# Product network on one core: pair products of the embeddings (a Gram matrix per batch) in place of 256 projections that are squared and summed

## The chip, the core and the metric

The kernel runs on one core of one Trainium2 chip. The metric is the device time of one execution in microseconds (us). The engines are named as in the profile: PE (matrix products; PEld is its loading of weights), DVE (vector), ACT (scalar), POOL (GpSimd, which also issues the gathers), SP (issues DMAs).

## The reference

For each of 2048 batches, 26 indices pick one row of 64 floats each from 26 tables. From these rows `emb` (26 x 64) come a linear part and, for each of 256 outputs, the length of a projection of the rows:

```python
emb = tables[jnp.arange(N_FEAT)[None, :], inputs]
flat = emb.reshape(B, N_FEAT * EMBED)
lz = flat @ lin_w + lin_b
delta = jnp.einsum('bfe,of->boe', emb, inner_w)
lp = jnp.sqrt(jnp.sum(delta * delta, axis=-1))
prod_out = jnp.concatenate([lz, lp], axis=1)
h = jax.nn.relu(prod_out @ w1 + b1)
return jax.nn.sigmoid(h @ w2 + b2)
```

`inner_w` is 256 x 26, `lin_w` 1664 x 256, `w1` 512 x 32 and `w2` 32 x 1, all fp32. The square of a length can also be written with the 26 x 26 dot products of the rows of one batch: the sum over f and g of `inner_w[o,f] * inner_w[o,g] * <emb_f, emb_g>`.

## The kernel before

Batches are taken in 16 tiles of 128. A setup folds `lin_w` with the first half of `w1` once (L323, L334), so that a tile's linear part gives 32 numbers directly. Then each tile passes through these steps:

- **Gather** (POOL, L261): 26 indirect DMAs, each of 128 rows of 256 bytes, one for each feature, into one of two buffers `emb`. POOL waits for the indices (`staged`) and until PE has turned the tile that used the buffer before.
- **Turn** (PE, L350): 16 transposes, so that features come to lie on partitions. ACT keeps the upper part of each value (`emb_hi`, L438), DVE the rest (`emb_lo`, L577): every product is made from such parts in a fast format.
- **Lay out anew** (SP, L187): 16 DMAs of 208 KB copy the parts into `emb_parts`, four copies deep.
- **Project** (PE, L370): 16 steps of two products of 512 columns give `delta`; ACT squares each step (L452), DVE sums the squares (L540, L560).
- **Linear part** (PE, L378): 64 products, four after each step.
- **Head**: ACT takes the root (L458), PE multiplies by the second half of `w1` (L385), DVE applies relu (L565), PE multiplies by `w2` (L391). After the last tile ACT applies the sigmoid (L485) and SP stores the result (L241).

The order is written out by hand: while a tile is projected, the next one is turned, and the head of the tile before is made, at fixed steps (`Plan`). Tiles 2 to 13 run in hardware loops; the others are written out. In the last two tiles POOL also sums some squares and issues some of the copies.

Of the kernel before, what the change touches and what calls it, by code (L numbers as in the profile page):

```python
# [4 lines left out]

Plan = namedtuple("Plan", "turn low root lp relu y keep_y")


def product_network_kernel(
# [20 lines left out]

    fp32 = mybir.dt.float32
    fp32r = mybir.dt.float32r
# [4 lines left out]
    AX_X = mybir.AxisListType.X  # L41
# [4 lines left out]
    HID = w1.shape[1]  # L46
    P = 128
    TILES = B // P
    Q = 4
    EG = E // Q  # L50
    R = F * Q
    PARTS = 4
    K = PARTS * F
    OH = O // P
    BANK = 512
    GRP = BANK // P
    GRPS = EG // GRP
    STEP_COLS = 2 * BANK
    STEP_E = 2 * GRP
    RUN = E // 2 // STEP_E  # L60
    STEPS = 2 * OH * RUN
    SUM_STEPS = 2
    SUMS = STEPS // SUM_STEPS
    PARTIAL = SUMS // OH
    LAST = TILES // 2 - 1
    GATHER = 16 * F
    REGROUP = 16 * PARTS

    USUAL = Plan(turn=8, low=4, root=6, lp=10, relu=5, y=13, keep_y=7)
    BUT_LAST = Plan(turn=11, low=4, root=6, lp=10, relu=5, y=13, keep_y=7)
    FINAL = Plan(turn=None, low=None, root=6, lp=8, relu=5, y=14, keep_y=7)

    table_rows = tables.rearrange("f v e -> (f v) e")
    idx_dram = r_inputs.rearrange("(p t) f -> p (t f)", p=P)
    out_dram = out.rearrange("(p t) o -> p (t o)", p=P)


    lin_dram = lin_w.rearrange("(r g) o -> r g o", g=EG)

    ctx = ExitStack()
    with ctx:
# [5 lines left out]


        idx_raw = sb("idx_raw", [P, TILES * F], i32)
        idx_lim = sb("idx_lim", [P, TILES * F])
        idx_neg = sb("idx_neg", [P, TILES * F])
        idx_pos = sb("idx_pos", [P, TILES * F])
        idx_row = sb("idx_row", [P, TILES, F], u32)
        feat_row = sb("feat_row", [P, TILES * F], i32)
        idx_stage = sb("idx_stage", [P, 2, F], u32)
        emb = [sb(f"emb{s}", [P, F, E]) for s in range(2)]
        emb_hi = [sb(f"emb_hi{s}", [R, P, EG], fp32r) for s in range(2)]  # L100
        emb_lo = [sb(f"emb_lo{s}", [R, P, EG], fp32r) for s in range(2)]
        emb_parts = [sb(f"emb_parts{s}", [K, Q, P, EG], fp32r) for s in range(2)]
        squares = sb("squares", [P, STEPS, STEP_COLS])
        part_sum = sb("part_sum", [P, OH, PARTIAL, P])
        sq_sum = sb("sq_sum", [P, OH, P])
        lp = sb("lp", [P, 2, OH, P])
        hid = sb("hid", [HID + 1, 2, P])
        y_all = sb("y_all", [P, TILES - 1])
        y_sig = sb("y_sig", [P, TILES])
        ident = sb("ident", [P, P])  # L110
        inner_sb = sb("inner_sb", [P, OH, F])
        inner_parts = sb("inner_parts", [P, OH, PARTS, F])
        innerT = sb("innerT", [K, OH, P], fp32r)

        lin_sb = squares[0:R, 0:EG * O // STEP_COLS, :].rearrange("r s (g o) -> r (s g) o", o=O)
        linT = sb("linT", [P, 2, 2, OH, R])
        fold_hi = sb("fold_hi", [R, EG, HID], fp32r)
        fold_lo = sb("fold_lo", [R, EG, HID], fp32r)
# [5 lines left out]


        delta = [ctx.enter_context(nc.psum_tensor(f"delta{i}", [P, STEP_COLS], fp32)) for i in range(2)]
        turned = [ctx.enter_context(nc.psum_tensor(f"turned{i}", [P, BANK], fp32)) for i in range(2)]
        head = [ctx.enter_context(nc.psum_tensor(f"head{i}", [P, BANK], fp32)) for i in range(2)]
        pre_h = [head[s][0:HID, 0:P] for s in range(2)]
        y_ps = [head[s][:, P:P + 1] for s in range(2)]  # L130
        bias_ps = head[0][0:HID, 0:1]


        idx_loaded = [sem(f"idx_loaded{i}") for i in range(2)]
        inner_loaded = sem("inner_loaded")
        lin_loaded = sem("lin_loaded")
        small_loaded = sem("small_loaded")
        feat_ready = sem("feat_ready")
        ident_ready = sem("ident_ready")
        ident_zero = sem("ident_zero")  # L140
        idx_limited = sem("idx_limited")
        idx_based = sem("idx_based")
        idx_positive = sem("idx_positive")
        rows_ready = sem("rows_ready")
        inner_high = sem("inner_high")
        inner_split = sem("inner_split")
        inner_turned = sem("inner_turned")
        innerT_ready = sem("innerT_ready")
        lin_turned = sem("lin_turned")
        linT_ready = sem("linT_ready")  # L150
        fold_done = sem("fold_done")
        fold_high = sem("fold_high")
        fold_ready = sem("fold_ready")
        bias_done = sem("bias_done")
        bias_ready = sem("bias_ready")
        ones_ready = sem("ones_ready")
        staged = sem("staged")
        gather_begun = sem("gather_begun")
        gathered = [sem(f"gathered{s}") for s in range(2)]
        tile_turned = sem("tile_turned")  # L160
        high_ready = sem("high_ready")
        low_ready = sem("low_ready")

        regrouped = [[sem(f"regrouped{s}_{q}") for q in range(Q)] for s in range(2)]
        regrouped_pool = [sem(f"regrouped_pool_{q}") for q in range(Q)]
        delta_done = sem("delta_done")
        squared = sem("squared")
        part_summed = sem("part_summed")
        folded = sem("folded")
        pool_summed = sem("pool_summed")  # L170
# [467 lines left out]
```

## Time and profile before

| | before |
|---|---|
| median of 3 runs | 577.48 us (576.37 to 579.12) |
| the profiled execution | 578.54 us, of which 576.7 us are the span from its first to its last instruction |
| PE, DVE, ACT, POOL busy | 70%, 68%, 57%, 71% of the span |
| mean granted clock of PE | 0.742 of full speed |
| gathers | 416, from 4.5 us to 524.1 us |

The span is the part of the execution that the trace shows; 1.84 us lie around it. A busy share is an average over a span of which the gathers fill all but the first 4.5 us and the last 53 us. Times in a timeline count from the start of the span. The granted clock is 1.00 (2.4 GHz) or 0.50 (1.2 GHz) in a stretch, or a mean of the two.

### The profile page before, as it was taken

Reading aid. Unit: us, or ns where it says so; the run is one execution under the profiler, and the core shown is the slowest. Engines: PE = TensorE matmul, PEld = TensorE weight load, DVE = VectorE, ACT = ScalarE, POOL = GpSimd, SP = SyncE. Lnnn points to the kernel's source line nnn. Section 1 sums busy time; section 2 is a strip of 40 time slices with the busy share of each in tenths; the row PEclk is TensorE's granted clock in tenths of the full one; section 3 lists DMA queues with packets and bytes.
Section 4 is the critical chain, followed back from the end, with each engine's and each line's share of the span. In section 5 each row is a group of like instructions: output and inputs, shape, how many; then the busy total and the mean of one; then the engine's idle time right before and its main releaser. Section 6 shows DMA issues by size and latency. Waiting matters only on the chain.

```text
span 576.7 us, 6324 instructions
## 1 busy us (share of the span) xinstructions
PE 402.6 (70%) x1990; PEld 297.6 (52%) x1990; DVE 390.7 (68%) x282; ACT 326.7 (57%) x350; POOL 411.3 (71%) x441
## 2 busy tenths in 40 slices
PE   0843586675868677777769687677769687688683
PEld 0842464454546455555546465455446464466462
DVE  2011667696967868686967868686867868686855
ACT  1212474665747555666657566556657565467564
POOL 6777777777777777777777777777777777775233
PEclk9999965687857776576876767775876767677777
DMA  6426848485675848585776848485766848483630
GB/s 142 38 28 125 163 79 181 57 188 103 140 151 99 177 76 188 71 184 99 155 134 117 172 78 189 66 187 84 161 129 118 171 75 185 65 186 80 171 68 1
DMA packets 24569, 70.36 MB, mean 122 GB/s; under 512 B 11013, under 2 KB 11141, under 8 KB 17797
## 3 DMA queue, kind: packets, MB, share of 16 engines
q1 hardware_dynamic: 10957, 55.28, 42.8%
q0 software_dynamic: 13600, 14.94, 20.5%
q8 instruction: 6, 0.10, 0.1%
q14 instruction: 6, 0.05, 0.0%
HBM read 15.64 MB, written 0.01 MB: 27 GB/s over the span
## 4 chain that ended last, share of the span: by engine, by line
POOL 63%; issue 22%; DMA 4%; PE 3%; SPq 2%; ACT 2%; DVE 2%; POOLq 0%; DVEq 0%; ACTq 0%
POOL emb L261 63%; DMA emb_parts<-emb_lo 3%; SPq L187 2%; PE delta L370 1%; ACT squares L452 1%; ACT emb_hi L438 1%; DVE part_sum L540 1%; PE turned L350 1%; DVE emb_lo L577 1%; PE head L378 1%; DMA emb<-in_L_rec_tables_dram,idx_stage 1%; DMA idx_raw<-in_r_inputs_dram 0%; PE head L385 0%; DVE sq_sum L560 0%; POOLq L267 0%
## 5 line engine op out<-in xcount | busy, mean ns | idle before, releaser
L261 POOL DMA_INDIRECT emb<-in_L_rec_tables_dram,idx_stage x416 | 393.2, 945 | 129.0 <-issue 126.4
L540 DVE TENSOR_REDUCE part_sum<-squares 128x128 f32<-128x2048 f32 x125 | 284.0, 2282 | 82.5 <-ACT squares L452 80.1
L452 ACT ACTIVATE squares<-delta 128x1024 f32<-128x1024 f32 x256 | 254.8, 1023 | 130.7 <-PE delta L370 127.0
L370 PE MATMUL delta<-emb_parts,innerT 104*128 104x512 f32 x512 | 231.0, 541 | 62.5 <-DMA emb_parts<-emb_lo 58.0
L370 PEld LDWEIGHTS delta<-emb_parts,innerT 104*128 104x128 f32 x512 | 104.5, 253 | 77.1 <-issue 31.7
L350 PE MATMUL turned<-ident,emb 128*104 128x128 f32 x256 | 63.1, 423 | 77.5 <-DMA emb<-in_L_rec_tables_dram,idx_stage 56.4
L438 ACT CAST emb_hi<-turned 104x512 fp32r<-104x512 f32 x64 | 61.2, 1023 | 85.5 <-PE turned L350 85.5
L577 DVE TENSOR_TENSOR emb_lo<-turned,emb_hi 104x512 fp32r<-104x512 f32 x64 | 64.0, 1047 | 67.1 <-ACT emb_hi L438 67.1
L350 PEld LDWEIGHTS turned<-ident,emb 128*104 128x104 f32 x256 | 45.2, 195 | 92.6 <-DMA emb<-in_L_rec_tables_dram,idx_stage 54.0
L378 PE MATMUL head<-emb_lo,fold_lo 104*32 104x128 f32 x256 | 73.7, 288 | 8.8 <-DVE y_all L570 8.7
L378 PE MATMUL head<-emb_hi,fold_lo 104*32 104x128 f32 x256 | 75.1, 293 | 0.0
L378 PE MATMUL head<-emb_lo,fold_hi 104*32 104x128 f32 x256 | 74.6, 291 | 0.0
L378 PE MATMUL head<-emb_hi,fold_hi 104*32 104x128 f32 x256 | 74.4, 291 | 0.0
L378 PEld LDWEIGHTS head<-emb_hi,fold_lo 104*32 104x32 f32 x256 | 34.7, 135 | 45.2 <-issue 29.7
L378 PEld LDWEIGHTS head<-emb_lo,fold_lo 104*32 104x32 f32 x256 | 34.9, 136 | 31.2 <-DVE y_all L570 14.4
L378 PEld LDWEIGHTS head<-emb_lo,fold_hi 104*32 104x32 f32 x256 | 36.2, 142 | 0.0
L378 PEld LDWEIGHTS head<-emb_hi,fold_hi 104*32 104x32 f32 x256 | 35.7, 139 | 0.0
L560 DVE TENSOR_REDUCE sq_sum<-part_sum 128x128 f32<-128x512 f32 x32 | 33.7, 1056 | 1.1
L281 POOL TENSOR_TENSOR squares<-squares 128x1024 f32<-128x1024 f32 (+2 forms) x9 | 12.7, 1413 | 21.1 <-ACT squares L452 20.6
L522 DVE CAST fold_hi<-head 104x512 fp32r<-104x512 f32 x1 | 0.7, 690 | 25.7 <-PE head L323 25.7
L385 PE MATMUL head<-lp,w_sb 128*32 128x128 f32 x64 | 13.0, 339 | 5.4 <-ACT lp L458 5.4
L428 ACT COPY linT<-delta 128x416 f32<-128x416 f32 x8 | 4.0, 505 | 19.6 <-PE delta L334 19.6
(41 smaller groups left out, 88.3 us busy)
## 6 DMA issues: line engine op xcount, KB each, us to landing
emb_parts<-emb_hi SPq DMA_DIRECT2D x126, 208.0 KB
emb_parts<-emb_lo SPq DMA_DIRECT2D x124, 208.0 KB
emb<-in_L_rec_tables_dram,idx_stage POOLq DMA_INDIRECT x416
squares<-in_L_rec_lin_w_dram SPq DMA_DIRECT2D x1, 1664.0 KB
emb_parts<-emb_lo POOLq DMA_DIRECT2D x4, 208.0 KB, 7.7
emb_parts<-emb_hi POOLq DMA_DIRECT2D x2, 208.0 KB, 7.1
idx_raw<-in_r_inputs_dram SPq DMA_DIRECT2D x1, 182.0 KB, 2.3
w_sb<-in_L_rec_w_dram SPq DMA_DIRECT2D x1, 64.0 KB
```

The source lines that it names most:

```text
L187: return eng.dma_start(emb_parts[s][part * F:(part + 1) * F, q, :, :].bitcast(fp32), src[q::Q, :, :].bitcast(fp32))
L261: nc.gpsimd.indirect_dma_start(emb[s][:, f, :], None, table_rows, bass.IndirectOffsetOnAxis(ap=idx_stage[:, s, f:f + 1], axis=0)).then_inc ...
L281: nc.gpsimd.tensor_tensor(sq[:, :, 0:es], sq[:, :, 0:es], sq[:, :, es:2 * es], ALU.add).then_inc(folded, 1)
L350: last = nc.tensor.transpose(turned[k % 2][0:R, g * P:(g + 1) * P], emb[s][:, :, :].rearrange("p f e -> p (f e)")[:, k * GRP + g::EG], ide ...
L370: last = nc.tensor.matmul(delta[step % 2][:, i * BANK:(i + 1) * BANK], innerT[:, h, :], emb_parts[s][:, q, b0:b0 + P // 4, :].rearrange("k ...
L378: last = nc.tensor.matmul(pre_h[s], w[:, g, :], x[s][:, :, g], start=(g == 0 and part == 0), stop=False)
L385: last = nc.tensor.matmul(pre_h[s], w1_sb[:, OH + h, :], lp[:, s, h, :], start=False, stop=(h == OH - 1))
L438: nc.scalar.copy(emb_hi[s][:, :, k * GRP:(k + 1) * GRP].rearrange("r b g -> r g b"), turned[k % 2][0:R, :].rearrange("r (g b) -> r g b", b ...
L452: nc.scalar.activation(squares[:, step, :], delta[step % 2][:, :], ACT.Square).then_inc(squared, 1)
L540: nc.vector.tensor_reduce(part_sum[:, h, k, :], squares[:, n * SUM_STEPS:(n + 1) * SUM_STEPS, :].rearrange("p s c -> p (s c)").rearrange(" ...
L560: nc.vector.tensor_reduce(sq_sum[:, h, :], part_sum[:, h, :, :].rearrange("p k b -> p b k"), AX_X, ALU.add).then_inc(half_summed, 1)
L577: nc.vector.tensor_tensor(emb_lo[s][:, :, cols].rearrange("r b g -> r g b"), turned[k % 2][0:R, :].rearrange("r (g b) -> r g b", b=P), emb ...
```

## The change

The tiling stays at 16 tiles of 128 batches, and all is now plain fp32 and written out without hardware loops. A tile's 128 partitions hold 64 batches with the first 13 features and the same 64 batches with the last 13; two such halves lie side by side. 26 gathers a tile, of the same 128 rows of 256 bytes, fill `emb` in four blocks of 8, 8, 8 and 2 gathers, each with its own semaphore. PE turns 13 pieces of 128 x 128 (4, 4, 4 and 1). ACT and DVE copy blocks alternately into `xt`, where each batch has 32 slots for its 26 features, the 64 values lying on partitions 0 to 63 or 64 to 127. PE then multiplies four batches at a time with themselves (32 products with 128 weight columns and 104 moving columns); from the result only the four 26 x 26 blocks on the diagonal are kept, by four small copies a step, ACT and DVE alternating over 8 steps. SP lays the 26 x 26 entries out anew by four DMAs of 91 KB a tile (`diag` to `pairs`). Meanwhile PE makes the linear part from `xt` (52 products of 64 columns). Then 14 products with `ww`, the products of pairs of columns of `inner_w` (made in the setup), give the sum of squares of both output halves; DVE, ACT and PE make the head. PE takes all of this in one order, tile after tile: a tile's head is finished before the next tile is turned.

The diff, cut to the loops over tiles and the helpers that they call:

```diff
-Plan = namedtuple("Plan", "turn low root lp relu y keep_y")
...
+            for t in range(1, TILES):
+                load_indices(sp, 0, slice(t, t + 1), idx_loaded[1])
+                load_indices(sp, 1, slice(t, t + 1), idx_loaded[1])
+            sp.dma_start(lin_sb[:, :, :], lin_dram).then_inc(lin_loaded, 16)
...
+            for t in range(TILES):
+                s = t % BUF
+                sp.wait_ge(diag_kept[0], (t + 1) * STEPS // 2)
+                sp.wait_ge(diag_kept[1], (t + 1) * STEPS // 2)
+                if t >= BUF:
+                    sp.wait_ge(square_done, t - BUF + 1)
+                for l in range(L):
+                    sp.dma_start(pairs[s][l * F:(l + 1) * F, :, :],
+                                 diag[s][0:F, l * Q:(l + 1) * Q, :]).then_inc(relaid[s], 16)
...
+            for t in range(TILES):
+                s = t % BUF
+                if t < 2:
+                    pool.wait_ge(rows_ready, t + 1)
+                if t >= BUF:
+                    pool.wait_ge(tile_turned, (t - BUF + 1) * NB)
+                for k, chunks in enumerate(BLOCKS):
+                    for c in chunks:
+                        for h in range(2):
+                            nc.gpsimd.indirect_dma_start(
+                                emb[s][:, c, h, :], None, table_rows,
+                                bass.IndirectOffsetOnAxis(ap=idx_row[:, t, h, c:c + 1], axis=0)
+                            ).then_inc(gathered[s][k], 16)
...
+            for t in range(TILES):
+                s, use = t % BUF, t // BUF
+                for k, chunks in enumerate(BLOCKS):
+                    n = t * NB + k
+                    pe.wait_ge(gathered[s][k], (use + 1) * len(chunks) * 2 * 16)
+                    if n >= 2:
+                        pe.wait_ge(xt_kept[k % 2], t * NB // 2 + k // 2)
+                    for i, c in enumerate(chunks):
+                        last = nc.tensor.transpose(turned[k % 2][:, i * P:(i + 1) * P],
+                                                   emb[s][:, c, :, :].rearrange("p h e -> p (h e)"), ident[:, :])
                     last.then_inc(tile_turned, 1)
...
+                pe.wait_ge(xt_kept[0], (t + 1) * NB // 2)
+                pe.wait_ge(xt_kept[1], (t + 1) * NB // 2)
...
                 for step in range(STEPS):
...
+                    n = t * STEPS + step
+                    h = step % 2
+                    rows = slice(h * E, (h + 1) * E)
+                    if n >= GRAMS:
+                        m = n - GRAMS
+                        pe.wait_ge(diag_kept[m % 2], m // 2 + 1)
+                    for g in range(GROUPS):
+                        b0 = step // 2 * STEP_B + g * QUAD
+                        last = nc.tensor.matmul(gram[n % GRAMS][:, g * K:(g + 1) * K],
+                                                xt[s][rows, b0:b0 + QUAD, :].rearrange("p b f -> p (b f)"),
+                                                xt[s][rows, b0:b0 + QUAD, 0:F],
+                                                start=True, stop=True)
+                    last.then_inc(gram_done, 1)
+                for f in range(F):
+                    for h in range(2):
+                        rows = slice(h * E, (h + 1) * E)
+                        nc.tensor.matmul(head[h][0:HID, 0:HB], fold[rows, f, :], xt[s][rows, :, f],
+                                         start=(f == 0), stop=False)
+
+                pe.wait_ge(relaid[s], (use + 1) * L * 16)
...
+                for oh in range(OH):
+                    for q in range(Q):
+                        last = nc.tensor.matmul(sums[:, oh * P:(oh + 1) * P], ww[:, q, oh, :], pairs[s][:, q, :],
+                                                start=(q == 0), stop=(q == Q - 1))
+                last.then_inc(square_done, 1)
+                pe.wait_ge(lp_ready, t + 1)
+                for h in range(2):
+                    for oh in range(OH):
+                        last = nc.tensor.matmul(head[h][0:HID, 0:HB], w1_sb[:, OH + oh, :],
+                                                lp[:, oh, h * HB:(h + 1) * HB],
+                                                start=False, stop=(oh == OH - 1))
+                last.then_inc(hid_done, 1)
+                pe.wait_ge(hid_ready, t + 1)
+                nc.tensor.matmul(sums[:, y_col + t:y_col + t + 1], hid[:, :], w2_sb[:, :],
+                                 start=True, stop=True).then_inc(y_done, 1)
+
+        def keep_turned(copy, s, k):
+            chunks = BLOCKS[k]
+            dst = xt[s][:, :, 0:F].rearrange("p b (u c) -> p c u b", u=2)[:, chunks[0]:chunks[0] + len(chunks), :, :]
+            return copy(dst, turned[k % 2][:, 0:len(chunks) * P].rearrange("p (c u b) -> p c u b", u=2, b=HB))
+
+        def keep_diagonal(copy, s, n):
+            step = n % STEPS
+            first = step % 2 * HB + step // 2 * STEP_B
+            for j in range(QUAD):
+                last = copy(diag[s][0:F, 0:F, first + j:first + STEP_B:QUAD].rearrange("p f g -> p g f"),
+                            gram[n % GRAMS][j * SLOTS:j * SLOTS + F, 0:GROUPS * K].rearrange(
+                                "p (g b f) -> p g b f", g=GROUPS, b=QUAD)[:, :, j, :])
+            return last
...
+            for t in range(TILES):
+                s = t % BUF
+                for k in range(0, NB, 2):
+                    act.wait_ge(tile_turned, t * NB + k + 1)
+                    keep_turned(nc.scalar.copy, s, k).then_inc(xt_kept[0], 1)
+                if t >= BUF:
+                    act.wait_ge(relaid[s], t // BUF * L * 16)
+                for step in range(0, STEPS, 2):
+                    act.wait_ge(gram_done, t * STEPS + step + 1)
+                    keep_diagonal(nc.scalar.copy, s, t * STEPS + step).then_inc(diag_kept[0], 1)
+                act.wait_ge(square_kept, t + 1)
...
+                dve.wait_ge(square_done, t + 1)
+                if t > 0:
+                    dve.wait_ge(lp_ready, t)
+                nc.vector.tensor_scalar(square[:, :, :].rearrange("p h b -> p (h b)"), sums[:, 0:OH * P], 0.0, None,
+                                        ALU.max).then_inc(square_kept, 1)
+                dve.wait_ge(hid_done, t + 1)
+                if t > 0:
+                    dve.wait_ge(y_done, t)
+                for h in range(2):
+                    last = nc.vector.tensor_scalar(hid[0:HID, h * HB:(h + 1) * HB], head[h][0:HID, 0:HB],
+                                                   hid_bias[:, :], 0.0, ALU.add, ALU.max)
+                last.then_inc(hid_ready, 1)
```

Here F is 26, E 64, P 128, HB 64, GROUPS and QUAD 4, GRAMS 3, STEPS 8, NB 4, BUF 2, L 4 and Q 7. DVE's loop is the odd counterpart of ACT's. The setup also loads the indices of tiles 1 to 15 by 30 DMAs ahead of `lin_w`, makes `ww` from 16 transposes and 7 products on DVE, and folds `lin_w` by 26 transposes and 52 products.

## Rows read from the trace of the kernel before

**Rows 1.** The page: the chain that ended last, shares of the span by engine.

```profile
POOL 63%; issue 22%; DMA 4%; PE 3%; SPq 2%; ACT 2%; DVE 2%; POOLq 0%; DVEq 0%; ACTq 0%
```

**Rows 2.** Groups by line (count | busy us, mean ns | idle before, releaser): the gathers.

```profile
L261 POOL DMA_INDIRECT emb<-in_L_rec_tables_dram,idx_stage x416 | 393.2, 945 | 129.0 <-issue 126.4 <-DVE idx_stage L505 2.6
```

**Rows 3.** Timeline of POOL (start, us, instruction, idle before): the first two gathers and the last.

```profile
4.51 1.39 POOL L261 DMA_INDIRECT emb<-in_L_rec_tables_dram,idx_stage  x1 [2.55 <-DVE idx_stage L505]
6.20 0.98 POOL L261 DMA_INDIRECT emb<-in_L_rec_tables_dram,idx_stage  x1 [0.30 <-issue]
...
523.20 0.94 POOL L261 DMA_INDIRECT emb<-in_L_rec_tables_dram,idx_stage  x1 [0.30 <-issue]
```

**Rows 4.** The chain in order of time (start, us, what), around tile 14's last gather.

```profile
490.74 3.82 DMA emb<-in_L_rec_tables_dram,idx_stage
494.61 1.11 PE turned L350 x4
```

**Rows 5.** Timeline of all engines, 549 to 577 us: the head of the last tile.

```profile
570.94 0.42 ACT L458 ACTIVATE lp<-sq_sum 128x256 f32<-128x256 f32 x1 [4.33 <-DVE sq_sum L560]
...
573.52 0.17 ACT L485 ACTIVATE y_sig<-head 128x1 f32<-128x1 f32 x1 [0.64 <-PE head L391]
573.71 0.38 SPq L241 DMA_DIRECT2D out_dram<-y_sig  x1
```

**Rows 6.** One line's records in a window (ns min/median/max, first and last start): fp32 on PE.

```profile
L385 PE MATMUL head<-lp,w_sb x4: 419/421/421, 571.4 to 572.0; 128*32 128x128 f32 x4
...
L385 PE MATMUL head<-lp,w_sb x4: 272/273/297, 557.3 to 557.6; 128*32 128x128 f32 x4
...
L323 PE MATMUL head<-w_sb,linT x16: 261/361/362, 30.7 to 33.2; 128*104 128x32 f32 x16
...
L350 PE MATMUL turned<-ident,emb x8: 421/421/458, 139.2 to 140.8; 128*104 128x128 f32 x8
```

**Rows 7.** Busy time by window, with the granted clock (PEclk), in the last tile.

```profile
549.60:555.00 5.40, 5.32 (x22) 3.94 (x23) 0.00 (x0) 3.07 (x3) 1.54 (x1) 0.50 0.65 126
555.30:563.00 7.70, 7.70 (x50) 5.90 (x49) 6.87 (x4) 7.34 (x9) 3.31 (x5) 1.00 0.00 1
```

**Rows 8.** Timeline of PE at the full clock: moving columns that lie 64 bytes apart.

```profile
556.83 0.29 PE L378 MATMUL head<-emb_hi,fold_lo 104*32 104x128 f32 x1
556.94 0.29 PE L378 MATMUL head<-emb_lo,fold_hi 104*32 104x128 f32 x1
```

**Rows 9.** Groups by line: copies out of PSUM and the head's small instructions.

```profile
L577 DVE TENSOR_TENSOR emb_lo<-turned,emb_hi 104x512 fp32r<-104x512 f32 x64 | 64.0, 1047 | 67.1 <-ACT emb_hi L438 67.1
...
L438 ACT CAST emb_hi<-turned 104x512 fp32r<-104x512 f32 x64 | 61.2, 1023 | 85.5 <-PE turned L350 85.5
...
L458 ACT ACTIVATE lp<-sq_sum 128x256 f32<-128x256 f32 x16 | 6.6, 412 | 4.3 <-DVE sq_sum L560 4.3
...
L565 DVE TENSOR_SCALAR hid<-head,hid_bias 32x128 f32<-32x128 f32 x16 | 5.3, 330 | 1.6 <-PE head L385 1.6
```

**Rows 10.** The copies that lay a tile out anew, by line: issue on SP, issue to landing.

```profile
L187 SPq DMA_DIRECT2D emb_parts<-emb_hi x126: 743/744/1767, 47.1 to 545.4; - x126
...
DMA to landing us min/median/max: 5.7/7.6/12.7
```

**Rows 11.** The page's DMA issues (size, us to landing): the first tiles' indices.

```profile
idx_raw<-in_r_inputs_dram SPq DMA_DIRECT2D x1, 26.0 KB, 1.8
```

**Rows 12.** Timeline of the setup: SP's issues of an index load and of `lin_w`; PE's first use.

```profile
1.19 0.42 SPq L207 DMA_DIRECT2D idx_raw<-in_r_inputs_dram  x1
...
4.42 0.31 SPq L215 DMA_DIRECT2D squares<-in_L_rec_lin_w_dram  x1
...
16.92 1.66 PE L334 MATMUL delta<-ident,squares 104*128 104x104 f32 x8 [9.27 <-DMA squares<-in_L_rec_lin_w_dram]
```

**Rows 13.** Timeline of DVE beside the first two gathers.

```profile
4.33 0.54 DVE L501 TENSOR_TENSOR idx_pos<-idx_lim,idx_neg 128x364 f32<-128x364 f32 x1
4.90 0.54 DVE L505 TENSOR_TENSOR idx_row<-idx_pos,feat_row 128x364 uint32<-128x364 f32 x1
```

More of the change, by code:

```diff
@@ L101, in product_network_kernel, with bank @@
[L101 to L108, printed above, removed]
+        def bank(name):
+            return ctx.enter_context(nc.psum_tensor(name, [P, BANK], fp32))
@@ L123, in product_network_kernel @@
         w2_sb = sb("w2_sb", [HID + 1, 1])
[L126 to L131, printed above, removed]
@@ L162, in product_network_kernel @@
[L162 to L170, printed above, removed]
-        half_summed = sem("half_summed")
+        xt_kept = [sem("xt_kept_act"), sem("xt_kept_dve")]
+        gram_done = sem("gram_done")
@@ new lines, in _ @@
+            for i in range(LIN_BANKS):
+                pe.wait_ge(linT_kept[i % 2], i // 2 + 1)
+                for f in range(4 * i, min(4 * i + 4, F)):
+                    bk, col = divmod(f, HALF_F)
+                    for oh in range(OH):
+                        last = nc.tensor.matmul(head[bk][:, col * HID:(col + 1) * HID],
+                                                linT[:, f, oh, :, :].rearrange("p r e -> p (r e)"),
+                                                w1_sb[:, oh, :], start=(oh == 0), stop=(oh == OH - 1))
@@ L454, in root @@
-            def root(j, s, first_use):
-                act.wait_ge(half_summed, count(j, s, OH, OH))
-                if not first_use:
-                    act.wait_ge(pre_h_done, count(j, s, 1, -1))
-                nc.scalar.activation(lp[:, s, :, :].rearrange("p h b -> p (h b)"),
-                                     sq_sum[:, :, :].rearrange("p h b -> p (h b)"), ACT.Sqrt).then_inc(lp_ready, 1)
-            def tile(j, s, before, after, plan=USUAL, pools_before=()):
-                for step in range(STEPS):
-                    if before is not None and step == plan.root:
-                        root(*before)
-                    if after is not None and step == plan.turn:
-                        keep_turned(*after)
-                    square_step(j, s, step, before is None, pools_before)
@@ L610, in _ @@
-            tile(LAST, 1, (LAST, 0), None, FINAL, shared=POOL_SUMS[LAST, 1])
-            relu(LAST, 1)
+            for i in range(1, LIN_BANKS, 2):
+                dve.wait_ge(lin_turned, i + 1)
+                keep_linear(nc.vector.tensor_copy, i).then_inc(linT_kept[1], 1)
+            dve.wait_ge(fold_done, 1)
+            nc.vector.tensor_copy(fold[:, HALF_F:, :].rearrange("p f n -> p (f n)"),
+                                  head[1][:, 0:(F - HALF_F) * HID]).then_inc(fold_kept[1], 1)
```

542 lines of the change are left out of this document (170 added, 372 removed).

## Prediction

> **What bounds the kernel now.** I read the chain of waits first. POOL holds 63% of the span and "issue" another 22% [rows 1], and the gathers' group has the same two parts: 393 us busy in 416 gathers and 126 us of idle time that nothing but issue ended [rows 2]. In the timeline of POOL the stream runs from 4.51 us to 523.20 + 0.94 = 524.1 us without a stop [rows 3], 519.6 us for 416 gathers or 1.249 us each, 32.5 us a tile. No row of POOL shows a wait for a free buffer. So the span of 576.7 us is 4.5 us of start, 519.6 us of gathers and 52.6 us of tail after the last one. PE, DVE and ACT, all busier than half, have slack in every tile but the last.
>
> **What stays.** The change keeps 416 gathers of the same form on the same queue. Their indices need one load and three DVE steps as before, so I take the start as unchanged (0 to +2 us, since the first tile now needs a load issued by ACT as well). If POOL never waits, the last gather again ends at 524.1 us, and the change is worth what it takes from the tail. Two things decide: the tail's new length, and whether one tile's chain keeps up with 32.5 us.
>
> **Prices.** An fp32 product shows as two records. At 1.2 GHz records of 128 moving columns start 0.21 us apart (four between 571.4 and 572.0), at 2.4 GHz 0.107 us [rows 6], 1.67 and 0.84 ns a column. Where few columns move, the weights set the pace: records with 104 weight and 32 moving columns come 2.5 us / 15 = 0.17 us apart at the slow pace, again 1.67 ns a weight column [rows 6]. A record thus costs the larger of its two column counts. Transposes of 128 columns are one record each, 0.21 us apart [rows 6].
>
> The tail, from the last gather's landing:
> - Landing: 3.8 us passed from the start of a tile's last gather to PE's first transpose [rows 4], so 523.2 + 3.8 = 527.0 us. The other 12 pieces have landed earlier and are turned by then.
> - Last block: one transpose, 0.46 us, one copy of 128 elements, by half of the head's 0.33 us and a little more (0.2 to 0.4), and two handovers: 1.0 us.
> - Dot products: 64 records with 128 weight columns, 13.6 us slow or 6.8 us fast. After a stop in the old last tile PE stayed at 0.50 for 5.4 us and was then at 1.00 [rows 7]. With 5 us slow I count 23 records, and 41 at 0.107: 9.5, with the pipe 9.8 us (6.8 to 13.9).
> - Relaying: the last step's four copies of 104 elements. A copy of 512 with a strided target takes 1.02 us [rows 9], 2 ns an element, so 0.21 each at least and 0.33 at most (a DVE instruction on 128): 1.3 us and 0.2 of handover. In the dot products the copies take 4 x 4 x 0.33 = 5.3 us of either engine, below PE's 9.8, so they hide there. Four issues on SP at the old pace of 0.74 us [rows 10] put the last one's start 2.4 us later. A landing takes between 1.8 us (26 KB [rows 11]) and 5.7 us (208 KB among 16 [rows 10]); 91 KB with an empty queue is nearer the first: 2.5. Together 6.4 us (5.5 to 9.5).
> - Linear part, on PE beside that: 104 records of 64 columns, 5.6 us fast, 11.1 slow. The columns lie 128 bytes apart. L378, one pass over 128 columns 64 bytes apart, takes 0.11 us even at full clock [rows 8], 0.86 ns a column. If both passes of a record read the columns anew, 0.11 us a record makes 11.4 us. L385 is the nearer form (fp32, 32 weight columns), so I take 5.6, hidden by the relaying, and keep +5 us for the range.
> - Pairs: 28 records of 128 columns: 3.0 fast, 6.0 slow; 3.3 with the pipe.
> - Head: DVE's pass over 256 columns, 0.45; the root 0.42; then 573.52 - 571.36 = 2.2 us from the end of the root to the sigmoid and 3.2 us from there to the end [rows 5]. 6.3 us.
>
> Sum: 1.0 + 9.8 + 6.4 + 3.3 + 6.3 = 26.8 us after 527.0. The span becomes 553.8 us; with the 1.84 us around it in the profiled execution 555.6. That execution lies 1.06 us above the median of the runs, which I leave. I add 1 us for POOL held up by DVE (below): 557 us. The old tail of 52.6 becomes 30. All fast the tail is 19 + 3 us, a time of 551; all slow and strided it is 36 + 3 us, 568.
>
> **Does a tile keep up?** PE now takes a tile as one chain: turn 4.2 us (13 transposes at 0.21 and copies of 1.02 behind two buffers), 9.8, 6.4, 3.3 and 3.1 for the head without the sigmoid: C = 26.8 us. PE starts late: SP issues 31 loads ahead of `lin_w`, at the old pace of seven from 1.19 to 4.42 us, 0.46 each [rows 12], so `lin_w` lands 12.5 us after about 16, at 28 us; the transposes and copies take some 10 us, and the 104 fold records with 128 weight columns 22 us at the slow pace at which the old fold ran throughout [rows 6]: first tile at 60 us. The 16 chains end before the gathers' own end as long as 60 + 16 C + 3.2 < 553.8, C < 30.7 us. The new waits: POOL queues the gathers of tile t+2 behind the turning of tile t, which comes at 64 us for tile 0, while POOL needs it at 69; PE's wait for `relaid` holds the whole tile behind it, and PE's wait for the root holds the next tile's transposes.
>
> **One rule against the change.** During the first two gathers DVE ran its index arithmetic in SBUF [rows 13]; they took 1.39 and 0.98 us [rows 3], against a mean of 0.945 [rows 2]. The new setup puts index arithmetic, memsets and spreading copies beside the gathers: some 14 instructions, about 5 us at 0.54 us for 364 columns. The rows bound their cost by 0.45 us and 5 us; I take 1, as the first gather may be long for another reason. The Trainium skill (SBUF — State Buffer, section "SBUF: two separate sides") says that a DVE copy of fp32 within SBUF locks GpSimd out of a shared port, so that it cannot write descriptors; by it the whole duration of such copies is lost. In the loop over tiles every DVE source is in PSUM, so either way this is paid once.
>
> **Rivals.**
> - *The chain is the bound (slower).* If PE stays at 1.2 GHz, C = 4.2 + 13.9 + 11.2 + 6.3 + 3.2 = 38.8 us, and the span 60 + 16 x 38.8 + 3 = 684 us. It decides from C = 30.7; 580 us is passed at C = 32.2. Half-slow dot products (11.4) with strided reads (11.4) give C = 33.4, so a time near 599. For it: the old fold ran 16 us without getting fast [rows 6], and each new tile has half-idle stretches (turning, head). Against it: with tensors of full columns the clock rose within 5.4 us [rows 7], and a chain that is late leaves PE no idle time in front of a tile. Chance 0.24.
> - *Strided linear part, gathers still the bound.* The tail is 5 us longer: 562 us. Chance 0.12.
> - *POOL held up by DVE in full.* 4 us on top of the 1 us: 561 us. Chance 0.07. This is where the rule of the Trainium skill named above leads.
> - *The stream or its start changes otherwise* (the new loads late, fetching of unrolled code), so that the change doesn't do what it says: the old tail's saving of 22 us is eaten from the front. Nothing in the rows speaks for more than 2 us: within the first case.
>
> **How the numbers follow.** Forecast 0.57, 550 to 563 us; 0.12 and 0.07 near it, below 570; 0.24 for the chain, spread from 570 to 690, of which 0.03 lies below 574.6, 0.03 within 0.5% of 577.5 us (about what a measurement of this kernel can tell from no change) and 0.18 above 580.4. So faster 0.57 + 0.12 + 0.07 + 0.03 = 0.79, same 0.03, slower 0.18. The range ends below at the all-fast tail, 550; above it reaches into the chain case to C = 32.8, 590 us, which leaves 0.16 above and 0.03 below.
>
> **What would show it.** POOL's timeline: 416 gathers 1.249 us apart and no wait for PE's turning; a wait there means the chain. PE's timeline of one tile: 26.8 us from first transpose to the last product, idle before the next; dot products at 0.11 us a record after some 5 us; records of the linear part at 0.055 or 0.11 us; PE's wait for `relaid` below 2 us. The tail after the last gather: 30 us. The prediction falls if POOL stands still, if a tile takes over 30.7 us, or if PE's granted clock is 0.50 through the dot products.

## The result and the profile after

The changed kernel takes 552.49 us (median; 552.21 to 552.50) beside 578.3 us for the kernel before (576.37 to 579.75): a ratio of 0.956, 95% interval 0.953 to 0.958. It is 4.5 us under the forecast of 557 us and inside its range. The profiled execution took 552.48 us, its span 550.7 us; the mean granted clock was 0.721.

The page of the changed kernel, chain of waits by engine, answers to [rows 1]:

```profile
POOL 71%; issue 23%; PE 3%; DMA 1%; SPq 0%; DVE 0%; POOLq 0%; ACT 0%; DVEq 0%
```

POOL's share rose for two reasons: the tail shrank, and the chain now stays with the gathers to the last one. In the kernel before it left them at tile 14's last gather [rows 4], 33 us ahead of the stream's end, and went on over SP's issues for that tile, whose last copy landed 3 us behind the stream's end, and over PE's products. In the chain before (start, us, what):

```profile
514.83 12.31 DMA emb_parts<-emb_lo
```

So the old tail of 52.6 us is the time from the stream's end to the span's end; it was not all a wait for the last gather.

The changed kernel's groups by line (count | busy us, mean ns | idle before, releaser). The gathers, now L200, are those of [rows 2], with the same 945 ns and as much issue (126.5 us beside 126.4); below them stand the dot products, whose 156.4 us are 9.8 a tile:

```profile
L200 POOL DMA_INDIRECT emb<-in_L_rec_tables_dram,idx_row x416 | 392.9, 945 | 128.7 <-issue 126.5
L273 PE MATMUL gram<-xt 64*128 64x104 f32 x1024 | 156.4, 419 | 12.3 <-ACT xt L307 6.5
```

POOL's timeline, beside [rows 3]: the stream starts 0.38 us earlier and ends 0.6 us earlier (522.61 + 0.94 = 523.55 us). In between no gather waits for PE. Apart from the first, one gather is longer than 0.95 us, that at 24.27:

```profile
4.13 1.11 POOL L200 DMA_INDIRECT emb<-in_L_rec_tables_dram,idx_row  x1 [2.20 <-DVE idx_row L367]
...
24.27 1.22 POOL L200 DMA_INDIRECT emb<-in_L_rec_tables_dram,idx_row  x1 [0.30 <-issue]
25.80 0.94 POOL L200 DMA_INDIRECT emb<-in_L_rec_tables_dram,idx_row  x1 [0.30 <-issue]
...
522.61 0.94 POOL L200 DMA_INDIRECT emb<-in_L_rec_tables_dram,idx_row  x1 [0.31 <-issue]
```

So of the 26.0 us that the span lost, 0.6 lie in the stream and 25.4 in the tail after it, which fell from 52.6 to 27.15 us. The chain in order of time (start, us, what) shows the new tail:

```profile
522.61 2.69 DMA emb<-in_L_rec_tables_dram,idx_row
...
537.87 0.75 SPq L175
...
540.24 2.35 DMA pairs<-diag
...
548.60 0.18 ACT y_sig L353
```

PE's timeline shows the same tile with the linear part, which the chain leaves out, and ahead of it the setup's end and the first tile:

```profile
41.03 22.24 PE L241 MATMUL head<-w_sb,linT 128*128 128x32 f32 x104
63.08 1.95 PE L254 MATMUL turned<-ident,emb 128*128 128x128 f32 x8
...
67.58 10.00 PE L273 MATMUL gram<-xt 64*128 64x104 f32 x64 [0.82 <-ACT xt L307]
77.52 5.91 PE L281 MATMUL head<-xt,fold 64*32 64x64 f32 x104
84.59 3.39 PE L290 MATMUL sums<-pairs,ww 104*128 104x128 f32 x28 [1.16 <-DMA pairs<-diag]
...
526.34 10.05 PE L273 MATMUL gram<-xt 64*128 64x104 f32 x64 [0.51 <-issue]
536.31 5.91 PE L281 MATMUL head<-xt,fold 64*32 64x64 f32 x104
542.64 3.39 PE L290 MATMUL sums<-pairs,ww 104*128 104x128 f32 x28 [0.41 <-DMA pairs<-diag]
```

The linear part ends at 542.22 us, the relaying at 540.24 + 2.35 = 542.59: they run beside each other and end 0.4 us apart.

What this view doesn't tell is the clock. Busy time by window (PE, PEld, DVE, ACT, POOL, granted clock, DMA share, GB/s) has it at 0.50 through the whole of the dot products and far into the linear part, and at 1.00 in the products of pairs:

```profile
528.00:532.00 4.00, 4.00 (x31) 4.00 (x29) 1.41 (x5) 2.66 (x8) 0.00 (x0) 0.50 0.00 0
532.00:536.00 4.00, 4.00 (x29) 4.00 (x27) 2.58 (x8) 1.92 (x6) 0.00 (x0) 0.50 0.01 4
536.00:540.00 4.00, 4.00 (x70) 3.82 (x71) 1.34 (x4) 0.76 (x3) 0.00 (x0) 0.50 0.10 23
543.00:546.00 3.00, 3.00 (x28) 2.84 (x26) 0.00 (x0) 0.00 (x0) 0.00 (x0) 1.00 0.03 5
```

Here the time agreed with the forecast and its mechanism did not. At 0.50 the prediction's own price of 0.213 us a record gives 64 x 0.213 = 13.6 us for the dot products; they took 10.05. It gives 11.1 us for the linear part; it took 5.91. Something made up for the slow clock twice, and the experiments look for it.

### The profile page after: what moved, and what is told of

It is laid out like the page before. It is cut to its first block, busy times and chain, and to the rows that moved or that the text cites. A ratio compares the mean times of both kernels' runs of the same rounds, so it can differ in the third digit from the quotient of the medians.

```text
span 550.7 us, 8733 instructions
## 1 busy us (share of the span) xinstructions
PE 418.7 (76%) x3654; PEld 386.7 (70%) x3654; DVE 135.1 (25%) x373; ACT 134.2 (24%) x324; POOL 393.9 (72%) x424
## 4 chain that ended last, share of the span: by engine, by line
POOL 71%; issue 23%; PE 3%; DMA 1%; SPq 0%; DVE 0%; POOLq 0%; ACT 0%; DVEq 0%
POOL emb L200 71%; PE gram L273 2%; PE sums L290 1%; DMA emb<-in_L_rec_tables_dram,idx_row 0%; DMA idx_raw<-in_r_inputs_dram 0%; DMA pairs<-diag 0%; SPq L175 0%; POOLq L62 0%; DVE diag L313 0%; PE head L296 0%; PE turned L254 0%; DVE square L419 0%; ACT lp L350 0%; PE sums L301 0%; DVE hid L425 0%
## 5 line engine op out<-in xcount | busy, mean ns | idle before, releaser
L200 POOL DMA_INDIRECT emb<-in_L_rec_tables_dram,idx_row x416 | 392.9, 945 | 128.7 <-issue 126.5
L273 PE MATMUL gram<-xt 64*128 64x104 f32 x1024 | 156.4, 419 | 12.3 <-ACT xt L307 6.5
L273 PEld LDWEIGHTS gram<-xt 64*128 64x128 f32 x1024 | 151.7, 312 | 17.3 <-ACT xt L307 8.2
L313 DVE COPY diag<-gram 26x104 f32<-26x104 f32 x256 | 85.4, 334 | 99.5 <-PE gram L273 96.9
L313 ACT COPY diag<-gram 26x104 f32<-26x104 f32 x256 | 85.5, 334 | 90.6 <-PE gram L273 88.3
L281 PE MATMUL head<-xt,fold 64*32 64x64 f32 x1664 | 94.6, 284 | 0.0
L281 PEld LDWEIGHTS head<-xt,fold 64*32 64x32 f32 x1664 | 90.3, 136 | 2.9 <-issue 2.9
L290 PE MATMUL sums<-pairs,ww 104*128 104x128 f32 x448 | 70.9, 332 | 19.4 <-DMA pairs<-diag 19.4
L290 PEld LDWEIGHTS sums<-pairs,ww 104*128 104x128 f32 x448 | 67.8, 243 | 23.7 <-DMA pairs<-diag 23.7
L254 PE MATMUL turned<-ident,emb 128*128 128x128 f32 x208 | 47.6, 383 | 44.4 <-DMA emb<-in_L_rec_tables_dram,idx_row 40.6
```

Of the source, the lines that this page charges most:

```text
L200: nc.gpsimd.indirect_dma_start(emb[s][:, c, h, :], None, table_rows, bass.IndirectOffsetOnAxis(ap=idx_row[:, t, h, c:c + 1], axis=0)).then ...
L254: last = nc.tensor.transpose(turned[k % 2][:, i * P:(i + 1) * P], emb[s][:, c, :, :].rearrange("p h e -> p (h e)"), ident[:, :])
L273: last = nc.tensor.matmul(gram[n % GRAMS][:, g * K:(g + 1) * K], xt[s][rows, b0:b0 + QUAD, :].rearrange("p b f -> p (b f)"), xt[s][rows, b ...
L281: nc.tensor.matmul(head[h][0:HID, 0:HB], fold[rows, f, :], xt[s][rows, :, f], start=(f == 0), stop=False)
L290: last = nc.tensor.matmul(sums[:, oh * P:(oh + 1) * P], ww[:, q, oh, :], pairs[s][:, q, :], start=(q == 0), stop=(q == Q - 1))
L313: last = copy(diag[s][0:F, 0:F, first + j:first + STEP_B:QUAD].rearrange("p f g -> p g f"), gram[n % GRAMS][j * SLOTS:j * SLOTS + F, 0:GRO ...
```

## The experiments

The theory formed on the trace: products on the two halves of the rows (partitions 0 to 63 and 64 to 127) run side by side. The linear part alternates halves at each product, the dot products every four. The rival: records follow one another, and a mixture of the two clocks gives the averages.

**Halves in turn.** Only the order of the linear part's products changes.

```diff
-                for f in range(F):
-                    for h in range(2):
+                for h in range(2):
+                    for f in range(F):
```

> The changed kernel with one edit: the 52 linear products of a tile take all 26 features of the first half (partitions 0 to 63), then all 26 of the second, instead of the halves by turns. Theory A (products on the two halves of the rows run side by side on PE, at 1.2 GHz): one half at a time, 104 records of 64 columns at 1.67 ns a column are 11.1 us a tile instead of 5.9; a tile's chain grows from 27.7 to some 32.2 us, over the 30.7 us at which the gathers stop being the bound; time 565 to 585 us, nearest 580. Theory B (they run one after another at 2.4 GHz, as the forecast assumed): the order does not matter, 5.9 us and 552.5 us.

It took 604.34 us, ratio 1.046 (1.041 to 1.051). PE's timeline of one tile (first two lines) and the gathers' group:

```profile
279.01 11.21 PE L281 MATMUL head<-xt,fold 64*32 64x64 f32 x104
290.15 5.40 PE L290 MATMUL sums<-pairs,ww 104*128 104x128 f32 x28
...
L200 POOL DMA_INDIRECT emb<-in_L_rec_tables_dram,idx_row x416 | 392.9, 944 | 140.8 <-issue 123.1 <-PE turned L254 15.5 <-DVE idx_row L367 2.2
```

The linear part takes 11.21 us, 0.108 a record, in place of 5.91. That is the rival of the chain, brought about: POOL waits 15.5 us for PE's turning, and C is 33.6 us on average (first transpose at 62.64, last product's end at 600.83, 16 tiles). The prediction had priced C = 33.4 at 599 us. What the expectation missed is that the products of pairs slow down too: 97.1 us in all 16 tiles (5.4 to 6.3 each) in place of 70.9, at a mean granted clock of 0.637 in place of 0.721.

**Half by half.** All 16 dot products of one half, then the other 16.

```diff
-                    h = step % 2
+                    h = step // (STEPS // 2)
...
-                        b0 = step // 2 * STEP_B + g * QUAD
+                        b0 = step % (STEPS // 2) * STEP_B + g * QUAD
...
-            first = step % 2 * HB + step // 2 * STEP_B
+            first = step // (STEPS // 2) * HB + step % (STEPS // 2) * STEP_B
```

> The changed kernel with the dot products of a tile in another order: all 16 products of one half of the rows, then all 16 of the other, in place of four by four. Theory A (products on different halves run side by side, and 10.05 us for 64 records of 0.213 us is owed to that at each turn from one half to the other): only one turn is left, so 64 x 0.213 = 13.6 us a tile, at 0.50; C rises from 27.7 to 31.2 us, still under the 32.5 us of a tile's gathers, so only the last tile shows it: 552.5 + 3.5 = 556 us. Theory B (the records take 0.157 us on average for another reason, as a mixture of the two clocks, one after another): the order changes nothing, 552.5 us.

555.63 us (555.52 to 557.03), ratio 0.962 (0.958 to 0.965). PE's timeline of the last tile:

```profile
526.24 13.22 PE L273 MATMUL gram<-xt 64*128 64x104 f32 x64 [0.51 <-ACT xt L307]
```

With one change of halves in place of seven the 64 records take 13.22 us, close to the 13.6 of records in turn, and the time grows by 3.1 us, the last tile's share. Theory A holds for the dot products as well.

**Dots by turns.** The other direction: the halves alternate at each product (four banks, one of them shared with the turning).

```diff
-                        last = nc.tensor.matmul(gram[n % GRAMS][:, g * K:(g + 1) * K],
...
+                        for h in range(2):
+                            rows = slice(h * E, (h + 1) * E)
+                            last = nc.tensor.matmul(gram[(n + h) % GRAMS][:, g * K:(g + 1) * K],
```

> The changed kernel with the dot products of two steps mixed: one product on the first half of the rows, one on the second, by turns, instead of four and four; the result banks are four instead of three (a bank of the transposes is the fourth) so that two steps can be open. Theory A (side by side at 1.2 GHz): 64 records at 0.213 us, two at a time, 6.8 us and the pipe, some 7.2 us a tile instead of 10.05; the tail and the time are 2.9 us shorter, 549.6 us. Theory B (one after another, slow for 5 us and then fast): 10 us as before, 552.5 us.

550.81 us (549.93 to 552.11), ratio 0.954 (0.951 to 0.957): the direction that A expects, though the interval overlaps that of the change. In the last tile the dot products take 7.0 us. PE's timeline behind them, and two windows:

```profile
533.81 5.89 PE L282 MATMUL head<-xt,fold 64*32 64x64 f32 x104
541.46 3.39 PE L291 MATMUL sums<-pairs,ww 104*128 104x128 f32 x28 [1.75 <-DMA pairs<-diag]
...
528.00:532.00 4.00, 4.00 (x40) 3.87 (x39) 2.60 (x8) 2.62 (x8) 0.00 (x0) 0.50 0.00 0
...
536.00:540.00 4.00, 3.70 (x68) 3.44 (x64) 0.00 (x0) 0.00 (x0) 0.00 (x0) 1.00 0.41 96
```

Three things follow. Some 40 records fall into 4 us of the dot products at 0.50 (the count takes in those that reach over a bound): 0.10 us each, half of 0.213, so a faster clock is not the reason. The linear part takes 5.89 us at 1.00, as at 0.50. And PE waits 1.75 us for `relaid`: the copies end 1.5 us behind the last dot product as before, but the landing takes 3.63 us from the last issue in place of 2.35, which takes back 1.3 of the 2.9 us that A promised. Why it does stays open.

**Gathers once.** POOL's loop ends after two tiles.

```diff
-            for t in range(TILES):
+            for t in range(BUF):
...
-                    pe.wait_ge(gathered[s][k], (use + 1) * len(chunks) * 2 * 16)
+                    pe.wait_ge(gathered[s][k], len(chunks) * 2 * 16)
```

> The changed kernel with the gathers of tiles 0 and 1 alone; later tiles work on the rows that lie in the two buffers (their results are of the wrong rows). It shows the chain of a tile without the stream. If the gathers are the bound and the chain is just below them: first tile at 63 us, 16 chains of 27.7 us (the mean of the first seven tiles, which follow each other without idle time) and 2.1 us, a span of 508 us and a time near 510. If the chain were the bound already: 552 us, no change. With every record one after another at 1.2 GHz, as the forecast's rival priced it: 38.8 us a tile, 684 us.

One run, 490.78 us. PE's tiles follow one another from 62.51 to 486.85 us: 26.5 us a tile, 1.2 under expectation, at a mean granted clock of 0.772. That is below the 32.5 us of a tile's gathers: in the changed kernel the stream is the bound, and the chain that would give 684 us is excluded.

**No linear part.** The head then lacks it.

```diff
-                for f in range(F):
-                    for h in range(2):
-                        rows = slice(h * E, (h + 1) * E)
-                        nc.tensor.matmul(head[h][0:HID, 0:HB], fold[rows, f, :], xt[s][rows, :, f],
-                                         start=(f == 0), stop=False)
...
-                                                start=False, stop=(oh == OH - 1))
+                                                start=(oh == 0), stop=(oh == OH - 1))
```

> The changed kernel without the 52 linear products of a tile (the head then lacks the linear part). If the gathers are the bound and the relaying of the dot products ends last in the tail: the stream is as before and PE waits some 6.3 us for the relaid entries instead of 0.4 to 1.2; 552.5 us, or up to 2.7 us more if PE's clock is lower in the 14 products after that wait. If PE's chain were the bound: 5.9 us less in each of 16 tiles, 458 us.

555.4 us (554.94 to 555.65), ratio 0.962 (0.959 to 0.965). PE's timeline of the last tile:

```profile
526.86 10.07 PE L273 MATMUL gram<-xt 64*128 64x104 f32 x64 [0.51 <-issue]
543.16 5.72 PE L285 MATMUL sums<-pairs,ww 104*128 104x128 f32 x28 [6.23 <-DMA pairs<-diag]
```

Taking 5.9 us of work away made the kernel slower. PE waits 6.23 us for the relaying, which is thus not shortened by PE being free, and behind the idle stretch the products of pairs start at 1.2 GHz: 5.72 in place of 3.39 us.

**Two queues.** Dots by turns, and two of the four relaying DMAs issued by ACT.

```diff
-                for l in range(L):
+                for l in range(0, L, 2):
...
+                for l in range(1, L, 2):
+                    act.dma_start(pairs[s][l * F:(l + 1) * F, :, :],
```

> The dot products by turns of the two row halves, as in the run before, and two of the four relaying DMAs of a tile issued from ScalarE's queue, after its own diagonal copies. With the products by turns the pairs of the last tile waited 1.75 us for the relaid block after the linear part had ended, and the four issues from SP took 4 x 0.74 = 3.0 us. Theory A (the issues, one after another on one queue, set when the block lands): two queues issue in half the time, 1.5 us sooner, so 550.8 - 1.5 = 549.3 us; it can't gain over 1.75, where the linear part ends last. Theory B (the landing, 2.4 us from the last issue, is set by the bytes and the descriptors, or ScalarE's issues come late behind its copies): no gain, 550.8 us.

548.7 us (548.32 to 549.2), ratio 0.949 (0.946 to 0.952). The chain:

```profile
535.31 0.78 ACTq L353
...
536.12 3.20 DMA pairs<-diag
539.36 3.40 PE sums L291 x28
```

The two issues on each queue take half the time of four, as A expected, and the landing takes 3.20 us from the last issue, beside 3.63 in "dots by turns" and 2.35 in the changed kernel: the split cost it nothing. The linear part ends at 533.35 + 5.89 = 539.24 us, so again both end together. This beats both kernels: 3.8 us under the changed one.

**Fillers, and the clock.** Three runs fill PE's wait for the last gathers with products on the identity that nobody reads, in the last tile alone; the changed kernel with 8 and 4 of them behind the second and third block:

```diff
                     last.then_inc(tile_turned, 1)
+                    if t == TILES - 1 and k in WARM:
...
+                        for _ in range(WARM[k]):
+                            nc.tensor.matmul(gram[0][:, 0:P], ident[:, :], ident[:, :], start=True, stop=True)
```

> The changed kernel as it is (dot products four at a time on one half, relaying from SP), with 8 fillers of 128 x 128 after the second block's transposes of the last tile and 4 after the third's. Theory A (dot products in runs on one half of the rows let the clock fall, so that it stood at 0.50 in this stage in every tile): it starts higher and falls, the dot products take 9 to 10 us as before, and the time stays at 551.5 to 552.5 us. Theory B (the clock was low because TensorE had waited for gathers before each tile): the dot products take 5.3 to 6.9 us in place of 10.05, the relaying starts 3 to 4.7 us sooner and the linear part, 5.9 us, ends as much sooner: 548 to 549.3 us.

553.43 us (551.24 to 558.36), ratio 0.958 (0.954 to 0.962): no gain. PE's timeline of the last tile, and a window:

```profile
527.71 0.27 PE L255 MATMUL turned<-ident,emb 128*128 128x128 f32 x1
528.49 2.18 PE L279 MATMUL gram<-xt 64*128 64x104 f32 x24 [0.51 <-ACT xt L313]
531.09 4.25 PE L279 MATMUL gram<-xt 64*128 64x104 f32 x40 [0.42 <-ACT diag L319]
...
542.44 5.02 PE L296 MATMUL sums<-pairs,ww 104*128 104x128 f32 x28 [1.28 <-DMA pairs<-diag]
...
528.00:532.00 4.00, 3.09 (x35) 2.95 (x36) 1.68 (x5) 2.29 (x8) 0.00 (x0) 1.00 0.00 0
```

The fillers did what B says: begun at 1.00, the dot products stay there and take 6.85 us. But they put the last block off by 2.4 us (527.71 against 525.35), and at 1.00 the diagonal copies already hold PE up (0.42). So they end 1.05 us sooner (535.34 us), but the landing takes 3.24 us in place of 2.35, which leaves 0.2 us. Behind PE's wait of 1.28 us for `relaid` the products of pairs ran in part at the slow clock, 1.6 us longer. For these three the time that B gave was missed.

> As the version with two queues, and in the last tile alone 20 products of 128 x 128 fp32 after the second block's transposes and 4 after the third's, on the identity, whose result is never read: they fill TensorE's wait for the last gathers, at whose end the clock stood at 0.50 in the runs before. Theory A (it is the waiting that lets the clock fall, and products that take turns over both halves hold it): the last tile's dot products take 5.3 us, as in the tiles where the clock stood at 1.00, and not 7.0, and the transposes 0.3 less; the linear part stays at 5.9: 549.3 - 2.0 = 547.3 us. Theory B (products of 64 rows let the clock fall whatever came before): 549.3 us or a little under. If the fillers run at 0.50 throughout they last 24 x 2 x 0.22 = 10.6 us and put off the last block by up to 4 us: 553 us.

548.17 us (547.08 to 549.88), ratio 0.947 (0.944 to 0.950), not to be told from two queues alone. Windows:

```profile
520.00:524.00 4.00, 1.59 (x14) 1.40 (x13) 0.00 (x0) 0.64 (x1) 2.77 (x3) 0.96 0.21 29
...
528.00:532.00 4.00, 4.00 (x40) 3.87 (x39) 2.35 (x8) 2.39 (x8) 0.00 (x0) 0.50 0.00 0
```

The fillers ended 1.5 us before the last block, and the clock was low again behind that gap. Ten fillers in place of 4, and 2 in the last copy's time, close it:

> As the version with two queues and fillers, with 10 fillers after the third block's transposes of the last tile in place of 4, and 2 more while the last block's copy is waited for, so that TensorE has no gap from the second block on. With 4, the fillers ended 1.5 us before the last gather landed, and the clock, at 0.96 while they ran, stood at 0.50 again for the dot products (7.0 us). Theory A (it is the gap that lets the clock fall, and dot products begun at 1.00 stay there): they run at 1.00 and are then limited by the diagonal copies, 8 steps x 1.35 us on two engines = 5.4 us behind the first step; from the first product to the last copy 6.7 us in place of 8.4 with two queues alone; 1.7 us sooner, so 548.7 - 1.7 = 547.0 us. Theory B (the clock falls in this stage whatever came before): 548.7 us, up to 0.5 more for fillers that end after the last landing.

Windows, then PE's timeline:

```profile
528.00:532.00 4.00, 3.04 (x49) 2.65 (x48) 3.78 (x13) 3.83 (x12) 0.00 (x0) 1.00 0.00 0
532.00:536.00 4.00, 4.00 (x78) 4.00 (x75) 1.17 (x4) 1.07 (x4) 0.00 (x0) 1.00 0.27 65
...
531.66 5.89 PE L288 MATMUL head<-xt,fold 64*32 64x64 f32 x104
537.48 3.39 PE L297 MATMUL sums<-pairs,ww 104*128 104x128 f32 x28
```

In the profiled execution (547.33 us) the clock holds at 1.00, and from the first dot product (526.44) to the last copy (533.21) it is 6.8 us, as A gave, now set by the copies of DVE and ACT. But the median of the five runs is 549.01 us (547.33 to 549.69), ratio 0.952 (0.950 to 0.953): the gain of the profiled tail is not seen in the time. The mean granted clock of the other four was 0.781 to 0.807 against 0.819; why they lack the gain stays open.

**Adjacent columns.** The run before, with another operand in the linear part.

```diff
-nc.tensor.matmul(head[h][0:HID, 0:HB], fold[rows, f, :], xt[s][rows, :, f],
+nc.tensor.matmul(head[h][0:HID, 0:HB], fold[rows, f, :], xt[s][rows, 2 * f:2 * f + 2, :],
```

> As the version without a gap, but the linear part's products read 64 columns that lie side by side (two batches' slots) in place of 64 columns 128 bytes apart: the linear part's numbers are therefore other ones than the reference's, and nothing else is left out. The linear part took 5.89 us at a granted clock of 1.00 and 5.91 us at 0.50. Theory A (reading columns 128 bytes apart takes 0.107 us a record at either clock, and the two halves side by side make 104 x 0.107 / 2 = 5.6 us): with adjacent columns a record takes 0.054 us at 1.00, and the linear part 2.8 to 3.0 us; the relaying, which had landed before the linear part ended, then ends last, so the time falls by under 2 us. Theory B (a product's fixed cost, or its weights, take 0.107 us whatever the columns): the linear part still takes 5.9 us and the time stays at 547 to 549.7 us.

One run, 548.45 us. PE's timeline:

```profile
532.87 3.10 PE L288 MATMUL head<-xt,fold 64*32 64x64 f32 x104
538.58 3.39 PE L297 MATMUL sums<-pairs,ww 104*128 104x128 f32 x28 [2.62 <-DMA pairs<-diag]
```

3.10 us in place of 5.89, and PE then waits 2.62 us for the relaying: the columns 128 bytes apart cost 2.8 us of this tile, which lie beside the relaying; in the time of this one run they don't show.

## Why the prediction was right in its time, and where its steps failed

- **The bound: right.** The stream kept its pace and set the end; the forecast of its length missed by 0.6 us. "Gathers once" shows the chain at 26.5 us against 32.5, under the forecast point of 30.7; "halves in turn" shows that beyond it the time goes where the rival put it (C = 33.6, 604 us).
- **The dot products: the size right by luck, the step wrong.** The prediction took 23 records at the slow and 41 at the fast clock, one after another, 9.8 us. There was no fast record: the clock stood at 0.50 from the first to the last, which the text had named as a sign that it falls. They took 10.05 us because the records of the two halves partly run side by side: 13.22 with one change of halves, 10.05 with seven, 7.0 with a change at each product. Two errors of some 3.7 us, of opposite sign, cancelled. The Trainium skill (TensorE: Matmul & The Clock Gate, section "Part 3: Packing small matmuls — row/col tiling") says that small products on different row groups run concurrently in the array. The three runs agree with it, and it should have been weighed beside the price of a record.
- **The linear part: the size right by luck, the step wrong twice.** "L385 is the nearer form" was the false choice: L378, with columns 64 bytes apart and 0.11 us at full clock [rows 8], was nearer. A record takes 0.108 us at 0.50 ("halves in turn": 11.21 us for 104, by the text's 11.1 slow or 11.4 strided alike). At 1.00 no profiled tile has one half alone, but 104 records in alternating halves take 5.89 us there, as long as at 0.50, and adjacent columns 3.10: by that one run it is the columns' distance that takes the gain of the clock away. The halves side by side made 5.9 of the 11.4 that stood in the text as a bound. With its products in the other order the time is 604 us, 47 above the forecast.
- **Relaying: right.** 6.4 us forecast, 6.2 measured (536.4 to 542.6); the issues at 0.74 us, the landing 2.35 against 2.5. That landing is not a constant: in four of the variants it took 3.2 to 3.6 us. It hides the linear part, as "no linear part" and "adjacent columns" show.
- **Products of pairs: the size right in the last tile, by luck.** They took 3.4 us against 3.3, at 1.00. But that clock came in the linear part, not after 5 us of dot products, and only seven of the 16 tiles have 3.39 us: the other nine took 5.0 to 6.3, up to 3 us more.
- **Landing and head: too long.** The landing took 2.69 us, not the 3.8 of [rows 4], a single gather of a tile in the midst of other traffic; over all gathers of the changed kernel it is 2.6 to 4.6, in the median 2.7. Traffic isn't shown to be the cause: with fillers on two queues the last gather took 3.67 us at a DMA share of 0.14, beside 0.69 there. The head took 4.6 us, not 6.3: from the root's end to the sigmoid 1.65 against 2.2 us, from there to the end 2.1 against 3.2 [rows 5]. Together 2.8 us; with the stream's 0.6 and the 1 us for POOL (next) that is nearly all of the 4.5 us by which the forecast was high.
- **POOL held by DVE: mis-sized.** I took 1 us. The gather at 24.27 us ran beside DVE's index arithmetic, at its end also beside the first spreading copy, and took 1.22 us, 0.28 more than the others; the next, at 25.80, lies beside the second spreading copy and took 0.94:

```profile
24.72 0.57 DVE L367 SCALAR_TENSOR_TENSOR idx_row<-idx_feat,idx_lim 128x390 uint32<-128x390 f32 x1
25.20 0.39 DVE L384 COPY inner_rows<-inner_sb 128x104 f32<-128x104 f32 x2
25.52 1.71 DVE L387 COPY inner_cols<-inner_sb 128x728 f32<-128x728 f32 x2
```

  The rule weighed ahead (the Trainium skill, SBUF — State Buffer, section "SBUF: two separate sides") would by itself cost an estimated 2.1 us, the time of the two copies' lines; the trace doesn't show that for this form of copy, and the measurement decides. In "dots by turns" the long gather (1.08 us) ended at 25.80 us, ahead of the first copy at 25.98, which speaks for the index arithmetic.
- **PE's start: 63.08 us, forecast 60.** The 30 index loads took 0.65 us each on SP, not 0.46, so `lin_w` was issued at 21.96 us and not at 16:

```profile
2.44 19.47 SPq L149 DMA_DIRECT2D idx_raw<-in_r_inputs_dram  x30
21.96 0.60 SPq L160 DMA_DIRECT2D lin_sb<-in_L_rec_lin_w_dram  x1
```

  Seven tiles later, at 257.22 us, PE had taken 27.7 us a tile; the slack of 4.8 us against 32.5 swallowed the delay, as the prediction's condition on C allowed.
- **Two figures of the text don't fit its own terms.** "19 + 3" and "36 + 3" us for the all-fast and the all-slow tail: the terms add up to 22.6 (relaying at 5.5) and 38.6 us behind the landing, and it is these that give 551 and, within 1 us, 568. And the old fold, called 16 us long, ran from 18.5 to 33.2 us.

## What to carry to other kernels

A sum that comes out does not prove its terms: check each against the sign that was named for it, here the granted clock and the pitch of the records, and look for a second error when one is found. For products that fill half of the rows, the order of issue is a resource: alternate halves at each product, and what takes 11.2 us takes 5.9 (at 0.50). When a stage is hidden beside another of equal length, shorten both or neither: taking 5.9 us of PE's work away gained nothing, and the products behind the wait ran slower.

## What the runs showed that was not expected

- An emptier tile can cost time through the clock. Without the linear part PE waits 6.2 to 7.1 us for `relaid` in each of the 16 tiles, and the 28 products of pairs take 5.1 to 6.3 us in all of them. Behind short waits it goes either way: in the changed kernel 1.16 us stand ahead of 3.39 us in tile 0 and ahead of 5.02 in tile 4, and in "adjacent columns" 2.62 us ahead of 3.39.
- What brings the clock down in the dot products isn't settled. Behind fillers they ran at 1.00 to the end (6.85 us); in tile 1 of the changed kernel they began at 1.00 behind short waits (24 records in 2.21 us, beside 2.18 behind the fillers), and the clock fell in their midst. PE's timeline, and windows of that stretch:

```profile
94.06 2.21 PE L273 MATMUL gram<-xt 64*128 64x104 f32 x24 [0.99 <-ACT xt L307]
96.64 6.50 PE L273 MATMUL gram<-xt 64*128 64x104 f32 x40 [0.37 <-ACT diag L313]
...
93.00:96.00 3.00, 2.01 (x25) 1.94 (x24) 0.60 (x2) 1.75 (x4) 2.20 (x3) 1.00 0.24 22
...
99.00:102.00 3.00, 3.00 (x24) 3.00 (x22) 2.31 (x8) 1.34 (x4) 2.08 (x4) 0.50 0.16 25
```

- The clock column reads 1.00 from the span's start until its first change near 97 us, while the first tile's dot products took 10.00 us, as long as the last tile's at 0.50. Ahead of the first change the durations are the better witness.
